# Layer 0 of a graph network: adjacency plans read only in marked groups, and one-hots of additional tiles built in the group's own step

**Trace summary.** How to read it: one execution, slowest core, us unless ns; L and a number is a source line. 1 busy time by engine, 2 the same in 40 slices (tenths; PEclk the granted TensorE clock), 3 DMA queues, 4 the chain that set the end, 5 groups by cost and what they waited for, 6 DMA issues and landing times. The chain is left out here.

```text
span 3551.3 us, 54356 instructions
## 1 busy us (share of the span) xinstructions
PE 2695.2 (76%) x11696; PEld 1462.8 (41%) x11697; DVE 1679.5 (47%) x4386; ACT 940.0 (26%) x1995; POOL 1222.5 (34%) x1194
## 2 busy tenths in 40 slices
PE   5999766666649999997869999989935983554440
PEld 2444211221128888886323333338833221222220
DVE  3444466666660000002138888851164766544437
ACT  1222245544421111000225555543311001111111
POOL 0000266666620000000137777730012502777760
PEclk9999866767669999999989999999977995555555
DMA  4343544444444333442368999950004643333331
GB/s 149 156 166 160 190 150 161 152 150 146 153 135 151 111 130 112 151 159 80 121 207 262 263 263 263 263 150 0 0 3 119 181 113 93 95 97 100 100 86 38
DMA packets 211694, 495.33 MB, mean 139 GB/s; under 512 B 52956, under 2 KB 92899, under 8 KB 204916
## 3 DMA queue, kind: packets, MB, share of 16 engines
q0 software_dynamic: 69056, 205.60, 19.8%
q1 hardware_dynamic: 131284, 225.38, 19.7%
q10 hardware_dynamic: 11104, 61.94, 4.3%
HBM read 373.05 MB, written 119.73 MB: 139 GB/s over the span
## 5 line engine op out<-in xcount | busy, mean ns | idle before, releaser
L1155 PE MATMUL l_summed<-acc,l_counts 128*128 128x256 f32 x2500 | 553.4, 380 | 33.1 <-DMA l_counts<-adjacency_table 33.1
L1155 PEld LDWEIGHTS l_summed<-acc,l_counts 128*128 128x128 f32 x2500 | 472.3, 190 | 96.1 <-DMA l_counts<-adjacency_table 33.5
L1396 POOL DMA_INDIRECT l2e_from_src<-message_src_table,src x392 | 376.7, 961 | 277.1 <-POOLq L1392 104.9
L773 POOL DMA_INDIRECT l_ring<-relation_table,src_type x392 | 384.7, 981 | 208.5 <-ACT l_rows L802 130.6
L1570 PE MATMUL l2e_edge_sum<-l2e_w_mix,l2e_mix 128*128 128x512 f32 x776 | 360.2, 607 | 26.5 <-DMA l2e_w_mix<-message_dst_table 26.5
L389 PE MATMUL rel_pair<-rel_weights,rel_x_t 128*128 128x512 f32 x832 | 359.8, 596 | 21.9 <-DMA rel_x_t<-in_x_t 21.9
L2255 POOL DMA_INDIRECT l3a_near_ring<-attention_table,src x196 | 211.5, 1079 | 330.7 <-PE l3a_bank L2415 179.6
L1405 ACT ACTIVATE l2e_hidden<-l2e_hidden 128x512 f32<-128x512 f32 x392 | 242.1, 630 | 250.1 <-DVE l2e_hidden L1476 248.3
L1476 DVE TENSOR_TENSOR l2e_hidden<-l2e_edge_sum,l2e_from_src 128x512 f32<-128x512 f32 x392 | 255.7, 686 | 9.5 <-PE l2e_edge_sum L1570 3.7
L389 PEld LDWEIGHTS rel_pair<-rel_weights,rel_x_t 128*128 128x128 f32 x832 | 158.9, 191 | 222.1 <-issue 222.1
L1267 POOL MEMSET acc<- 128x13312 f32 x1 | 11.2, 11192 | 684.8 <-POOLq L611 684.8
(11 more groups left out here) (373 smaller groups left out, 3617.0 us busy)
## 6 DMA issues: line engine op xcount, KB each, us to landing
l_counts<-adjacency_table SPq DMA_DIRECT2D x250, 320.0 KB, 5.1
relation_table<-acc ACTq DMA_DIRECT2D x26, 2048.0 KB, 6.4
adjacency_table<-l_counts SPq DMA_DIRECT2D x25, 1600.0 KB
l3a_row_bytes<-edge_byte_table SPq DMA_DIRECT2D x98, 192.0 KB, 3.4
l2e_dst_all<-dst_by_group_table SPq DMA_DIRECT2D x98, 128.0 KB
l2e_mix<-in_edge_attr_t SPq DMA_DIRECT2D x98, 128.0 KB
l2e_w_mix<-message_dst_table SPq DMA_DIRECT2D x98, 128.0 KB
message_src_table<-l2t_rows SPq DMA_DIRECT2D x26, 256.0 KB
```

Of the source, the lines that this page charges most:

```text
L773: pool.indirect_dma_start(ring[:, t % RING, :], None, st.rel_rows, bass.IndirectOffsetOnAxis(ap=st.src_type[:, t:t + 1], axis=0)).then_inc ...
L1155: last = pe.matmul(bank[:, 0:D], counts[:, n % KEPT, b, :], st.acc[:, of:of + D], start=(b == 0), stop=(b == NL - 1))
L1396: pool.indirect_dma_start(from_src[:, k, :], None, st.src_rows, bass.IndirectOffsetOnAxis(ap=st.src[:, t:t + 1], axis=0)).then_inc(src_in[ ...
```

**Old kernel.**

- median of 3 runs: 3564.37 us (3559.46 to 3566.12)
- profiled execution: 3552.78 us, span 3551.3 us
- mean granted TensorE clock: 0.827 of full speed
- PE busy: 2695.2 us (76%)
- DVE busy: 1679.5 us (47%)
- POOL busy: 1222.5 us (34%)
- ACT busy: 940.0 us (26%)

**Task.**

```python
# layer 0: x is 3125 x 256, 16 relations
transformed = jnp.einsum('ni,rio->rno', h, weight)
msg = transformed[rel_type, src] * norm
out = jax.ops.segment_sum(msg, dst, num_segments=h.shape[0])
...
x = _layernorm(x + _L0_gnn_ref(x, L0_gnn_weight, edge_weight1, src, dst, edge_type_16), axis=-1)
x = _layernorm(x + _L1_gnn_ref(x, edge_index, L1_gnn_w1, L1_gnn_b1, L1_gnn_w2, L1_gnn_b2), axis=-1)
...
```

**Modification.** A new reader of layer 0's plan words takes a fourth field, one bit at position 21, which the transform stage sets for a group when either of its two windows has additional tiles. TensorE and VectorE read the window plans only where the bit is set. VectorE no longer builds the additional tiles' one-hots one step ahead, at the end of the one-hots of the following group; it builds them at the beginning of the group's own step, ahead of the strays.

```diff
@@ -149,6 +149,20 @@
              field(word, 15, 6, PAD_NODE // SPAN)) for word in words]
 
 
+def layer0_plans(nc, eng, st, trip):
+
+
+    _, words = nc.values_load_multi_w_load_instructions(
+        st.plans[0:1, bass.ds(2 * trip, 2)], engines=[eng.engine],
+        skip_runtime_bounds_check_because="the fields are taken out of it before they are used")
+
+    def field(word, low, bits, most):
+        value = (word >> low) & ((1 << bits) - 1)
+        return eng.snap(nc.s_assert_within(value, 0, most, skip_runtime_bounds_check_because="the transform stage packs it so"))
+
+    return [(field(word, 0, 5, NW - 1), field(word, 5, 5, NW - 1), field(word, 10, 5, NW), field(word, 21, 1, 1)) for word in words]
+
+
 def strays_before(nc, eng, st, group):
 
     value = eng.value_load(st.strays[0:1, bass.ds(group, 1)]) & 4095
@@ -346,6 +360,7 @@
         edge_of, first_last, few_i = sb("edge_of", [NG, 2, 2], F32), sb("first_last", [NG, 2, 2], F32), sb("few_i", [NG, 2], I32)
         plan_i = sb("plan_i", [NG, 2, 2], I32)
         plan_row, steps = sb("plan_row", [1, 2 * NG, 2], I32), sb("steps", [1, 3, 2 * NG], F32)
+        has_few = sb("has_few", [1, NG], I32)
         split, split_f = sb("split", [P, 2, NT], I32), sb("split_f", [P, 2, NT], F32)
         highs_in, plan_set, plan_out, plan_in, moved = (sem(n) for n in ("highs_in", "plan_set", "plan_out", "plan_in", "moved"))
         turn = sem("turn")
@@ -514,6 +529,14 @@
                 link(dve.tensor_single_scalar(st.window_plans[:], plan_row[:, :, 0], 9, ALU.logical_shift_left))
                 link(dve.tensor_tensor(st.window_plans[:], st.window_plans[:], plan_row[:, :, 1], ALU.bitwise_or))
 
+            def mark_plans():
+
+                few_of = plan_row[:].rearrange("a (g h) f -> a g h f", h=2)
+                link(dve.tensor_tensor(has_few[:], few_of[:, :, 0, 1], few_of[:, :, 1, 1], ALU.max))
+                link(dve.tensor_single_scalar(has_few[:], has_few[:], 1, ALU.min))
+                link(dve.tensor_single_scalar(has_few[:], has_few[:], 21, ALU.logical_shift_left))
+                link(dve.tensor_tensor(st.plans[:], st.plans[:], has_few[:], ALU.bitwise_or))
+
             def fetch_visit(q):
 
 
@@ -588,6 +611,7 @@
             bytes_of_edges()
             evacuate(2, 0)
             message_groups()
+            mark_plans()
             evacuate(2, 1)
             with dve.Fori(3, HW - 1) as it:
                 for h in range(2):
@@ -697,18 +721,16 @@
             act.activation(std[:], var[:], ACT.Sqrt).then_inc(rooted, 1)
 
 
-def adjacency_plans(nc, eng, st, group):
-
-
-    _, words = nc.values_load_multi_w_load_instructions(
-        st.window_plans[0:1, bass.ds(2 * group, 2)], engines=[eng.engine],
-        skip_runtime_bounds_check_because="the fields are taken out of it before they are used")
-
-    def field(word, low, bits, most):
+def adjacency_plan(nc, eng, st, window):
+
+
+    word = eng.value_load(st.window_plans[0:1, bass.ds(window, 1)])
+
+    def field(low, bits, most):
         value = (word >> low) & ((1 << bits) - 1)
         return eng.snap(nc.s_assert_within(value, 0, most, skip_runtime_bounds_check_because="the transform stage packs it so"))
 
-    return [(field(word, 0, 9, -(-NT // FEW)), field(word, 9, 9, NT - VISITS)) for word in words]
+    return field(0, 9, -(-NT // FEW)), field(9, 9, NT - VISITS)
 
 
 def few_before(nc, eng, st, window):
@@ -827,23 +849,24 @@
             pe.sem_inc(stored[1], 16)
             pe.wait_ge(ones_set, 1)
 
-            def count(it, u, h, plan):
-
-
-                few, _ = plan
+            def count(it, u, h, has_few):
+
+
                 q = 2 * (TURN * it + u) + h
                 slot = 2 * (u % 2) + h
                 bank = counted[h]
                 pe.wait_ge(hot_set, q + 1)
                 pe.wait_ge(evacuated, q + 1)
                 pe.matmul(bank[:, 0:COUNTS], src_hot[:, slot, 0, :], dst_hot[:, slot, 0, :], start=True, stop=False)
-                with pe.If(few > 0):
-                    before = few_before(nc, pe, st, q)
-                    with pe.Fori(0, few) as j:
-                        pe.wait_ge(few_set, before + j + 1)
-                        for i in range(FEW):
-                            last = pe.matmul(bank[:, 0:COUNTS], few_src[:, i, :], few_dst[:, i, :], start=False, stop=False)
-                        last.then_inc(few_used, 1)
+                with pe.If(has_few > 0):
+                    few, _ = adjacency_plan(nc, pe, st, q)
+                    with pe.If(few > 0):
+                        before = few_before(nc, pe, st, q)
+                        with pe.Fori(0, few) as j:
+                            pe.wait_ge(few_set, before + j + 1)
+                            for i in range(FEW):
+                                last = pe.matmul(bank[:, 0:COUNTS], few_src[:, i, :], few_dst[:, i, :], start=False, stop=False)
+                            last.then_inc(few_used, 1)
                     pe.sem_inc(turn, 1)
                 place = FINE * (2 * (u % SLOT) + h)
                 pe.matmul(bank[:, bass.ds(FINE * (2 * it + u // SLOT), FINE)], st.ident_b[:], st.ident_b[:, place:place + FINE],
@@ -888,10 +911,9 @@
             def groups(it, many):
                 for u in range(many):
                     if u % 2 == 0:
-                        plans = message_plans(nc, pe, st, TURN // 2 * it + u // 2)
-                    windows = adjacency_plans(nc, pe, st, TURN * it + u)
+                        plans = layer0_plans(nc, pe, st, TURN // 2 * it + u // 2)
                     for h in range(2):
-                        count(it, u, h, windows[h])
+                        count(it, u, h, plans[u % 2][3])
                     scatter(it, u, plans[u % 2][2])
                     fold_slots(it, u)
 
@@ -927,12 +949,12 @@
                                                  ALU.is_equal)
                     last.then_inc(hot_set, 1)
 
-            def build_few(it, u, windows):
+            def build_few(it, u):
 
 
                 g = TURN * it + u
                 for h in range(2):
-                    few, first = windows[h]
+                    few, first = adjacency_plan(nc, dve, st, 2 * g + h)
                     with dve.If(few > 0):
                         before = few_before(nc, dve, st, 2 * g + h)
                         with dve.Fori(0, few) as j:
@@ -1011,23 +1033,23 @@
             def groups(it, many, ahead):
                 for u in range(many):
                     if u % 2 == 0:
-                        plans = message_plans(nc, dve, st, TURN // 2 * it + u // 2)
-                    strays(it, u, plans[u % 2])
+                        plans = layer0_plans(nc, dve, st, TURN // 2 * it + u // 2)
+                    plan = plans[u % 2]
+                    with dve.If(plan[3] > 0):
+                        build_few(it, u)
+                        dve.sem_inc(turn, 1)
+                    strays(it, u, plan)
                     build_fold(it, u)
                     if ahead or u + 1 < many:
                         following = it + (u + 1) // TURN, (u + 1) % TURN
-                        windows = adjacency_plans(nc, dve, st, TURN * it + u + 1)
                         fetch_keys(*following)
                         build_near(*following)
                         build_windows(*following)
-                        build_few(*following, windows)
-                    add(it, u, plans[u % 2])
-
-            windows = adjacency_plans(nc, dve, st, 0)
+                    add(it, u, plan)
+
             fetch_keys(0, 0)
             build_near(0, 0)
             build_windows(0, 0)
-            build_few(0, 0, windows)
             with dve.Fori(0, EIGHTS) as it:
                 groups(it, TURN, True)
             groups(EIGHTS, REST, False)
```

**Estimate beforehand.** The prediction took VectorE to pace layer 0's edge stage, with TensorE and the gathers rarely the limit. Its terms, -42 - 8 + 8 + 13 = -29 us, rounded to -30, gave 3534 us, range 3512 to 3556.

**After the run.** Run time went up by 0.59%.

The change made the kernel slower: 3582.15 us, median of five runs (3578.65 to 3584.32), against 3559.46 us for the kernel before in the same measurement (3557.04 to 3566.12). The ratio is 1.0059, with a 95% interval of 1.0045 to 1.0074. Nearly all of the difference lies in the edge stage of layer 0: from its first to its last fold one-hot it took 603.6 us before (417.0 to 1020.6) and 628.6 us after (417.1 to 1045.7), 25.0 us more, while the profiled span grew by 27.8 us.

The account below looks back on a forecast made before the run.

Parts of the forecast that it names:

- where the saving lies: Layer 0's edge stage: VectorE's unhidden gap before the copy of the keys, 41.9 us over 80 of 98 groups, goes.
- The additional operations in the transform stage: Transform stage: five tiny operations are added and stay hidden, at no cost in the sum.
- the saving: Layer 0's edge stage: VectorE no longer reads and unpacks plan words in every group, -42 us.
- TensorE's own reading: TensorE, ahead of its first count: about half of the remaining groups gain from the dropped reading, 8 us.
- the new test: Edge stage: one more test per group, 0.1 us or less each, some 8 us.
- the price of the move: Additional tiles, 13 pairs built after TensorE arrives: about 2 us each, half charged for TensorE's slack, 13 us.
- The way named as the strongest to the other side: Eight-group loop: jump over the larger block leaves loaded code, 12 turns cost 87 us, about 3622 us; slower overall: 0.11.

**Why the prediction was wrong.**

The prediction had the change some 30 us faster. It is 22.7 us slower: 3582.15 us against 3559.46 us.

**The main cause.** The one-hots of additional tiles (those beyond the third of a window, built in steps of two) were built one step ahead before, while TensorE was still busy with the group before; after the change they are built when TensorE has already begun the group's counts, and it waits for them: 50.9 us over 14 steps, where the kernel before shows 3.4 us. With the build put back one step ahead and the window plans, the words that give the number of additional tiles, still read only in marked groups, the kernel took 3532.44 us, a ratio of 0.9944 to the kernel before, where the full change has 1.0059. With the move of the build alone it took 3605.93 us, a ratio of 1.0153. The ratio of the full change comes from a set of its own, so ratios are compared and not times. The two parts of the change roughly add up:

| ratio to before | plans read always | read where marked |
|---|---|---|
| built one step ahead | 1 | 0.9944 |
| built in the group's own step | 1.0153 | 1.0059 |

The move costs 1.15% (41 us) with the marked reading, where the test moves together with the build, and 1.53% (54 us) without it; the marked reading brings 0.56% to 0.94% (20 to 33 us). The sum is a loss of 0.59%. (The medians of the two kernels that change one part alone, against 3554.35 us for the kernel before in their set, give a cost of 51.6 us and a gain of 21.9 us.)

What the runs don't separate is how the move's cost divides into the wait itself and slower matmuls. From the first to the last fold one-hot of the edge stage (VectorE builds one in each group, for TensorE's total), the mean granted clock was 0.63 of full speed in both kernels that build in the group's own step, and 0.68 and 0.69 in the two that build ahead. TensorE's matmuls there took 402.5 and 409.9 us in the first two, 391.3 and 375.6 us in the others.

**Right: where the saving lies.** The prediction placed it in VectorE's gap before the copy of the keys, with which the one-hots of the following group begin. That gap, 41.9 us, went to nothing, and the marked reading alone made the kernel 22 us faster (3554.35 to 3532.44). The additional operations in the transform stage, four in the diff and not five, were hidden as forecast: the first fold one-hot of the stage came at 417.1 us, where it came at 417.0.

**Wrong in size: the saving.** The prediction took the gap at its full length, 42 us, added 8 us for TensorE's own reading and took off 8 us for the new test, at 0.1 us or less in each group. The runs gave 20 to 33 us. With the additional tiles left out of both kernels it was 26.4 us. There the gap before the keys fell from 42.6 us to nothing, but the gaps before the fold one-hot grew by 28.8 us, mostly by 0.6 to 0.8 us each in the three groups of a turn, after its first, that read new plan words and make the test right behind it. With the build and its test put behind the one-hots of the following group, these gaps were as short as in the kernel before (0.75, 1.63 and 0.72 us on average, against 0.76, 1.51 and 0.67). Other waits grew in that kernel instead, in the stretch from 440 to 1010 us: VectorE's for TensorE's total from 14.2 to 25.9 us, ScalarE's for gathered rows from 5.6 to 24.7 us, and TensorE's for the fold one-hot from no recorded wait to 25.7 us. So the other engines took up part of the saved time; how much of each wait lies on the chain is not shown.

**The step that failed: the price of the move.** The prediction counted 13 additional steps in the stretch that it read (the stage has 15), took about 2 us of VectorE's work for each, 1 us of one-hots and 1 us of reading, and charged half of it, 13 us, because TensorE had some slack. Two things were wrong in it. First, the slack doesn't help at that place. VectorE starts the build only after its add, which needs TensorE's total of the group before; TensorE goes straight on from that total to the next counts, so it arrived first in all 14 steps of the stretch from 440 to 1040 us. Its wait for the one-hots grew from 3.4 to 50.9 us, about as much as the move cost. Second, the step is longer than its one-hots and its reading: before the first one-hot VectorE sat idle for 53.0 us in all over the 14 steps. Two of these cases are the long gap at the beginning of a turn (8.33 and 9.28 us), which was there before as well; the other 12 took 3.0 us on average. With the move alone it was 45.9 us over 14 steps; the reading of the window plans lies in that gap too, and took only about 0.5 us a group in the kernel before. By the ratios the move cost 41 to 54 us, 2.7 to 3.6 us a step, and not 13 us.

**The way named as the strongest to the other side was not the one.** The prediction feared that the jump over the larger block would cost a further 7.22 us gap in each turn of the eight-group loop, 87 us in all. With the additional tiles left out, every group makes that jump, and the changed kernel took 3511.56 us against 3537.95 us for the kernel before with the same left out. The long gap that opens a turn was 7.5 us on average there, against 7.4, and no second one appeared. The true way was in the prediction's own sum, as a term marked down to half.

On the long gaps, the Trainium skill, page "Runtime: NRT & Kernel Launch", section "Instruction fetch mechanics", says that a taken branch to a place that isn't loaded makes the engine wait until its code has been fetched. The gap of 6.0 to 8.2 us before the fold that opens a turn, in every turn of the kernel before from the second on, agrees with it. No run here took that branch away, so it is not shown to be the cause. Why the gaps before the third, fifth and seventh fold of a turn grew stays open as well.

**What to carry to other kernels.**

Work that one engine does a step ahead for another should be priced, when it moves into the step itself, at the other engine's whole wait for it, and not at the first engine's busy time: look in the order of waits for who arrives first. Rare cases can outweigh common ones: 15 steps in 98 groups cost more than a saving in every group brought. When a test has to be moved to save a reading, carry the following group's bit in the plan word, so that the work can stay ahead.

**What the runs showed of the hardware that was not expected.**

- VectorE lost more time on entering the rarely taken block than in it: it was idle for 1.4 to 4.7 us before the first one-hot in 12 of 14 steps, and each of the step's four one-hots took about 0.3 us. How much of that is the reading of plan words and how much the branch wasn't separated. With the block placed behind the one-hots of the following group, and the same reading inside it, the wait of the same kind was 15.2 us over 12 cases instead of 53.0 over 14.
- The test that skips the block came with longer gaps only in groups whose plan words had just been read. With the additional tiles left out of both kernels, the mean gap before the fold one-hot was longer in the changed kernel by 0.65, 0.79 and 0.60 us in the third, fifth and seventh group of a turn, which read a new pair of words, and by at most 0.22 us in the groups between, which make the same test and jump. The gap of 6 to 8 us at each turn's beginning stayed as it was.
- TensorE's granted clock in the stage was lower in some stretches with more waits: in five stretches of 100 us from 460 to 960 us it was 0.66 to 0.71 before, between the levels of 1.2 and 2.4 GHz, and 0.56 to 0.70 after. The matmuls of additional tiles took 513 ns (median) before and 526 ns after. Over the whole stage it was 0.63 in both kernels that build in the group's own step, and 0.67 to 0.69 in the kernel before and the three others. What this adds to the loss was not measured by itself; for the same matmuls TensorE was busy 11.3 us longer in the stage after the change.
